# Attention: the rotation's sum and two normalisations' subtraction on Pool, and unread 512-column matmuls on TensorE

**Trace summary.** How to read it: one execution, slowest core, us unless ns; L and a number is a source line. 1 busy time by engine, 2 the same in 40 slices (tenths; PEclk the granted TensorE clock), 3 DMA queues, 4 the chain that set the end, 5 groups by cost and what they waited for, 6 DMA issues and landing times. The chain is left out here.

```text
span 518.9 us, 10055 instructions
## 1 busy us (share of the span) xinstructions
PE 400.9 (77%) x3128; PEld 327.8 (63%) x3128; DVE 356.2 (69%) x1148; ACT 257.4 (50%) x515; POOL 213.8 (41%) x268
## 2 busy tenths in 40 slices
PE   2451589998899966878887878796987889999810
PEld 1441378887798855656575656555576778888700
DVE  4898134546776758999999999774264654467846
ACT  2521236765555453756556565745644356555400
POOL 4487744573544311121224234042145557335522
PEclk9999999999999965999989898977898799999965
DMA  9612611113111018950000000001012121133131
GB/s 283 227 36 78 194 47 52 47 51 88 47 42 32 23 51 257 318 163 21 21 11 7 17 10 13 11 28 46 17 42 51 37 57 51 47 89 98 56 96 41
DMA packets 32690, 37.69 MB, mean 73 GB/s; under 512 B 4992, under 2 KB 27520, under 8 KB 32240
## 3 DMA queue, kind: packets, MB, share of 16 engines
q1 hardware_dynamic: 27632, 27.32, 17.5%
q0 software_dynamic: 4544, 9.35, 5.5%
q10 hardware_dynamic: 464, 0.38, 0.4%
HBM read 26.64 MB, written 20.36 MB: 91 GB/s over the span
## 5 line engine op out<-in xcount | busy, mean ns | idle before, releaser
L1157 ACT ACTIVATE stage<-ps 128x512 f32<-128x512 f32 x78 | 46.6, 597 | 94.6 <-PE ps L722 82.9
L1729 DVE TENSOR_REDUCE mx<-ps 128x4 f32<-128x1024 f32 x64 | 77.3, 1214 | 9.7 <-PE ps L834 9.1
L1211 ACT ACTIVATE stage<-ps 128x1024 f32<-128x1024 f32 x64 | 65.4, 1022 | 29.1 <-PE ps L845 28.2
L1619 DVE TENSOR_TENSOR ring_hi<-ps,ring_hi 128x512 fp32r<-128x512 f32 x78 | 53.9, 691 | 37.8 <-ACT ring_hi L1164 29.2
L745 PE MATMUL ps<-w_hl,ring_hi 128*128 x234 | 67.0, 354 | 1.0 <-DVE stage L1627 0.9
L1613 DVE TENSOR_TENSOR bx<-ps,bx 128x128 fp32r<-128x128 f32 x78 | 22.4, 287 | 65.5 <-ACT bx L1139 51.8
L499 POOL DMA_INDIRECT expert_y<-stage x39 | 38.9, 997 | 61.2 <-DVE stage L1627 60.9
L746 PE MATMUL ps<-w_hl,ring_hi 128*128 x312 | 62.0, 240 | 0.0
L499 POOL DMA_INDIRECT expert_y<-stage,arena x39 | 38.9, 996 | 55.8 <-DVE stage L1627 54.0
L480 POOL DMA_INDIRECT sorted_x<-rows,place_at x32 | 35.6, 1112 | 56.9 <-DVE place_at L1445 50.3
L746 PEld LDWEIGHTS ps<-w_hl,ring_hi 128*128 128x128 f32 x312 | 55.9, 197 | 0.0
(11 more groups left out here) (195 smaller groups left out, 1032.9 us busy)
## 6 DMA issues: line engine op xcount, KB each, us to landing
sorted_x<-fill SPq DMA_DIRECT2D x8, 1096.5 KB, 16.7
stage<-w SPq DMA_DIRECT2D x16, 256.0 KB, 6.9
y_got<-expert_y SPq DMA_DIRECT2D x24, 128.0 KB, 2.3
stage<-sorted_x SPq DMA_DIRECT2D x39, 64.5 KB
arena<-sorted_x SPq DMA_DIRECT2D x39, 64.5 KB
x_tok<-x SPq DMA_DIRECT2D x4, 256.0 KB, 5.0
sorted_x<-rows,place_at POOLq DMA_INDIRECT x64
stage<-sel SPq DMA_DIRECT2D x1, 1024.0 KB
```

The lines of the kernel that those rows point to most:

```text
L1157: act.activation(g_full[:, s, :], ps[:, H_BANK, :], ACT.Gelu).then_inc(g_done, 1)
L1211: act.activation(prob[:, 2 * v:2 * v + 2, :], ps[:, at:at + 2, :], ACT.Exp, scale=SCALE)\
L1619: vec.tensor_tensor(bg_lo[:, s, :, :].rearrange("p c n -> p (c n)"), ps[:, G_BANK, :], bg_hi[:, s, :, :].rearrange("p c n -> p (c n)").bit ...
L1729: vec.tensor_reduce(mx[:, t, :].rearrange("p (r g j) -> p r j g", r=2, g=2)[:, pair, 2 * jp:2 * jp + 2, :], ps[:, at:at + 2, :].rearrange( ...
```

**Timings so far.**

| | before |
|---|---|
| median of 3 runs | 524.6 us (517.86 to 525.63) |
| the profiled execution | 520.76 us |
| its span | 518.9 us |
| mean granted TensorE clock | 0.919 |
| TensorE busy | 400.9 us (77%), 3128 matmuls |
| VectorE busy | 356.2 us (69%) |
| ScalarE busy | 257.4 us (50%) |
| Pool busy | 213.8 us (41%) |

**Computes.**

```python
x = x + 0.5 * ffn(layernorm(x))       # x: 8 x 256 x 128, float32
x = x + attn(layernorm(x))
x = x + 0.5 * ffn(layernorm(x))
# attn: q, k, v = x @ w.T in 16 heads of 8; q and k rotated (t*cos + swapped*sin);
#       softmax(q k^T / sqrt(8)) v, then @ w_o.T
# ffn:  logits = x @ Wg + bg; the top 2 of 8 experts, weights softmax(top 2);
#       expert e: gelu(x @ W1[e] + b1[e]) @ W2[e] + b2[e]    (128 -> 512 -> 128)
#       layernorm(x + weighted sum) * gamma + beta
```

**Change tried.** Pool gets the sum of the rotation and the rounding of it into its high part (`rotated`), and the subtraction and scaling of the normalisation before attention (`att_apply`) and, for the units made in attention, of the one before the second expert layer (`pre_rstd`). VectorE loses them; its maxima of step 6 move ahead of the gating, and the subtraction that makes `gap` moves to the end of the gating. TensorE gets `keep_busy`: matmuls of 512 columns into a bank of PSUM that is free at that place, whose results nobody reads. Counted through the program there are 96 of them: 12 in blocks 1 and 2 of the first expert layer, 5 ahead of attention, 20 in its first batch, 6 in the second, 8 in each of the next five, and 13 in the last.

```diff
@@ -434,3 +434,3 @@
         def _(gp):
-            def att_rstd(i):
+            def att_apply(i):
@@ -441,2 +441,9 @@
                 gp.tensor_tensor(rstd[:, :], rstd[:, :], neg_half[:, 0:BT], ALU.pow).then_inc(rstd_ready, 1)
+                gp.wait_ge(rstd_ready, 2 * i + 2)
+                if i:
+                    gp.wait_ge(a_xt_filled, i)
+                for t in range(BT):
+                    op = gp.tensor_scalar(xn[:, t, :], x_tok[:, i * BT + t, :], mv[:, t, 0:1], rstd[:, t:t + 1],
+                                          ALU.subtract, ALU.mult)
+                op.then_inc(a_ln_done, 1)
@@ -449,2 +456,8 @@
                 gp.tensor_tensor(frstd[:, t], frstd[:, t], neg_half[:, 0:many], ALU.pow).then_inc(rstd_ready, 1)
+                if u >= FIRST_UNIT:
+                    gp.wait_ge(rstd_ready, 2 * u + 2)
+                    for c in range(first, first + many):
+                        op = gp.tensor_scalar(rows1[:, c, 0:D], x_tok[:, c, :], fmv[:, c, 0:1], frstd[:, c:c + 1],
+                                              ALU.subtract, ALU.mult)
+                    op.then_inc(ln_done, 1)
@@ -491,3 +504,9 @@
-            def low_rotated(b, p):
+            def rotated(b, p):
+                gp.wait_ge(sin_done, b + 1)
+                if b:
+                    gp.wait_ge(rot_ready, b)
+                gp.tensor_tensor(rot, t_cos, t_sin, ALU.add).then_inc(rot_sum, 1)
+                gp.wait_ge(rot_sum, b + 1)
+                gp.tensor_copy(rot_hi[:, p, :, :], rot).then_inc(rot_hi_done, 1)
                 gp.wait_ge(rot_hi_done, b + 1)
@@ -510,9 +529,9 @@
                 if i == 24:
-                    att_rstd(0)
+                    att_apply(0)
                 if i == 26:
-                    att_rstd(1)
+                    att_apply(1)
                 if i == 29:
-                    low_rotated(0, 0)
+                    rotated(0, 0)
                 if i == 31:
-                    low_rotated(1, 1)
+                    rotated(1, 1)
@@ -557,6 +576,6 @@
                 if more:
-                    low_rotated(b + 2, p)
+                    rotated(b + 2, p)
                 if norm:
                     post_rstd_of(b + 3)
-                    att_rstd(b + 3)
+                    att_apply(b + 3)
                 if 3 <= b < BATCH - 1:
@@ -606,3 +625,3 @@
             post_rstd_of(2)
-            att_rstd(2)
+            att_apply(2)
             for b in range(BATCH):
@@ -628,2 +647,6 @@
+            def keep_busy(bank, many):
+                for _ in range(many):
+                    pe.matmul(ps[:, bank, :], w1_hi[:, 0, 0:P], w1_hi[:, 0, :], start=True, stop=True)
+
             def transpose_x(u):
@@ -781,2 +804,4 @@
                         turn_rows(n0 + s + 1)
+                    if phase == 0 and 1 <= s < 3:
+                        keep_busy(Y_BANK, 4 * s)
                     if 1 <= s <= SLOTS:
@@ -848,5 +873,8 @@
+            def scores_owned(b, u):
+                pe.wait_ge(max_done, SU * b + u + 1)
+
             def scores_free(b, u):
-                pe.wait_ge(max_done, SU * b + u + 1)
+                scores_owned(b, u)
                 if u % 4 == 0:
@@ -869,4 +897,9 @@
                     pe.wait_ge(max_done, MAX_BUF + SU)
+                if v == 0:
+                    pe.wait_ge(exp_done, STEPS * b + v + 1)
+                    keep_busy(EXP_BANK, 8 if b == 0 else 3)
                 if scores_next:
                     scores_free(b + 1, v)
+                if b == 0 and v == 1:
+                    keep_busy(2, 4)
                 if v % 4 == 0:
@@ -942,2 +975,5 @@
                 step(b, p, 1, place_next)
+                if last:
+                    pe.wait_ge(max_done, MAX_BUF + SU * BATCH)
+                    keep_busy(Y_BANK, 2)
                 if tail:
@@ -950,2 +986,4 @@
                 step(b, p, 2, place_next)
+                if last:
+                    keep_busy(Y_BANK, 4)
                 if tail:
@@ -955,2 +993,4 @@
                     if tail:
+                        scores_owned(b + 1, 3)
+                        keep_busy(2 * (3 % MAX_BUF), 2)
                         pe.wait_ge(y_ready, 2 * b - 1)
@@ -959,2 +999,8 @@
                 if place_next:
+                    if b:
+                        scores_owned(b + 1, 4)
+                        keep_busy(2 * (4 % MAX_BUF), 1)
+                    else:
+                        pe.wait_ge(exp_done, STEPS * b + 4 + EXP_BUF)
+                        keep_busy(EXP_BANK, 8)
                     pe.wait_ge(qk4_ready, 4 * b + 8)
@@ -971,5 +1017,7 @@
                 if last:
-                    pe.wait_ge(max_done, MAX_BUF + SU * BATCH)
+                    keep_busy(Y_BANK, 2)
                     router(FIRST_UNIT + b - 2)
                 elif b >= 2:
+                    scores_owned(b + 1, 5)
+                    keep_busy(2 * (5 % MAX_BUF), 2)
                     pe.wait_ge(yt_ready, b)
@@ -991,2 +1039,4 @@
                     place_shifted(b + 1, q, 0)
+                else:
+                    keep_busy(M1, 2)
                 step(b, p, 6, place_next)
@@ -1077,2 +1127,3 @@
                 pe.wait_ge(y_done, SLOTS)
+                keep_busy(X_BANK, 5)
                 first_scores(SU - 1)
@@ -1343,13 +1394,2 @@
-            def norm_apply(dst, src, count, norm, i):
-
-                _, var_ready, rstd_ready = norm
-                vec.wait_ge(var_ready, i + 1)
-                vec.wait_ge(rstd_ready, 2 * i + 2)
-                for t in range(count):
-                    last = vec.tensor_scalar(dst(t), src(t), mv[:, t, 0:1], rstd[:, t:t + 1],
-                                             ALU.subtract, ALU.mult)
-                return last
-
-
             def x_tile(g, t, n):
@@ -1399,4 +1439,2 @@
                 vec.wait_ge(gate_steps, at.now())
-                vec.tensor_tensor(gap[:, first:first + many], top[:, 0:many, 1], top[:, 0:many, 0], ALU.subtract)\
-                    .then_inc(gap_ready, 1)
                 for t in range(many):
@@ -1414,2 +1452,4 @@
                                   picks[:, u % 2, 1, 0:many, :], ALU.add).then_inc(members_set, 1)
+                vec.tensor_tensor(gap[:, first:first + many], top[:, 0:many, 1], top[:, 0:many, 0], ALU.subtract)\
+                    .then_inc(gap_ready, 1)
@@ -1694,8 +1734,6 @@
-            def a_norm(b, stats_part=True, apply_part=True):
-                if stats_part:
-                    norm_stats(lambda t: x_tile(b, t, BT), BT, att_norm, b)
-                if apply_part:
-                    norm_apply(lambda t: xn[:, t, :], lambda t: x_tile(b, t, BT), BT, att_norm, b)\
-                        .then_inc(a_ln_done, 1)
+            def a_norm(b):
+                if b:
+                    vec.wait_ge(a_ln_done, b)
+                norm_stats(lambda t: x_tile(b, t, BT), BT, att_norm, b)
@@ -1708,2 +1746,4 @@
                 vec.wait_ge(qk_filled, b + 1)
+                if b:
+                    vec.wait_ge(rot_sum, b)
                 vec.tensor_tensor(t_cos, ps[:, bank, :].rearrange("p (m n) -> p m n", m=2),
@@ -1716,8 +1756,2 @@
                                   rope_sb[:, 1:2, :].broadcast_to([P, 2, SEQ]), ALU.mult).then_inc(sin_done, 1)
-                vec.wait_ge(sin_done, b + 1)
-                if not (isinstance(b, int) and b == 0):
-                    vec.wait_ge(rot_ready, b)
-                vec.tensor_tensor(rot, t_cos, t_sin, ALU.add).then_inc(rot_sum, 1)
-                vec.wait_ge(rot_sum, b + 1)
-                vec.tensor_copy(rot_hi[:, p, :, :], rot).then_inc(rot_hi_done, 1)
@@ -1772,7 +1806,5 @@
                     vec.wait_ge(x_done, 3)
-                    a_norm(2, apply_part=False)
+                    a_norm(2)
                 if place_next:
                     maxima(b + 1, 2)
-                if b == 0:
-                    a_norm(2, stats_part=False)
                 if tail:
@@ -1805,2 +1837,4 @@
                     rotate_sin(b + 2, p)
+                if place_next:
+                    maxima(b + 1, 6)
                 if b >= 2:
@@ -1810,4 +1844,2 @@
                     combine(b + 3, apply_part=False)
-                if place_next:
-                    maxima(b + 1, 6)
                 if norm:
@@ -1815,3 +1847,3 @@
                     vec.wait_ge(x_done, b + 4)
-                    a_norm(b + 3, apply_part=False)
+                    a_norm(b + 3)
                 if place_next:
@@ -1819,6 +1851,2 @@
                     negate(b + 1, 1)
-                if norm:
-                    a_norm(b + 3, stats_part=False)
-                if tail:
-                    pre_apply(FIRST_UNIT + b - 1)
                 if b == BATCH - 2:
@@ -1838,7 +1866,5 @@
                     vec.wait_ge(x_done, 2)
-                    a_norm(0, apply_part=False)
-                if s == 27:
-                    a_norm(0, stats_part=False)
-                    a_norm(1, apply_part=False)
+                    a_norm(0)
                 if s == 28:
+                    a_norm(1)
```

(2 more changed lines are left out.)

**Forecast.** The prediction took VectorE and TensorE as both close to their limit in attention, with a low clock at its start and end. 5 us from VectorE plus 8 us from the clock, 13 us, took 524.6 to 512 us, range 501 to 523.

**After the run.** Change in run time: +1.6%.

| | before | after |
|---|---|---|
| median of 10 runs | 522.27 us (517.86 to 525.63) | 529.52 us (528.51 to 532.74) |
| profiled execution, its span | 520.76 us, 518.9 us | 531.15 us, 529.3 us |
| mean granted TensorE clock | 0.919 | 0.935 |

The kernel became slower: ratio 1.0155, 95% interval 1.0114 to 1.0196.

The account below looks back on a forecast made before the run.

Parts of the forecast that it names:

- VectorE loses 2.1 us a batch, I take 0.9 of it: In attention, VectorE loses 12.6 us over about six batches, 2.1 a batch; 0.9 a batch is won, 5 us.
- the limit at 95%: In attention, unread matmuls take TensorE from 85% to about 95%, the limit before VectorE's 2.1 us are all won.
- the rotated values come 1 to 2 us later, which the placing matmuls should not notice: In attention, Pool delivers rotated values some 1 to 2 us later; placing matmuls, at a batch's end, should not notice.
- the clock gives 8 us net: At attention's start and end, low clock loses 5 and 5.1 us; twice that with neighbouring stretches, half won back: 8 us.
- The rival given in the prediction: Unread matmuls delay waited-for matmuls, clock falls anyway: half of 22 us on the path, 5 us won, 531 us; slower 0.06.

**Why the prediction was wrong.**

The forecast was 512 us, with 501 to 523 as its range: 5 us from VectorE's lighter batches and 8 us from the clock, taken off 524.6 us (the median of 10 runs was 522.3). The kernel took 529.5 us, 1.55% more than before. Neither of the two gains came, and a term put at nothing, the later rotated values, cost time.

**The main cause.** The rotation's sum and rounding on Pool, together with the new place of the step-6 maxima in VectorE's order, cost more than all the rest brings. With both undone in the changed kernel it took 523.6 us, a ratio of 0.9993 to the kernel before instead of 1.0155. Either one undone takes back most of it: 1.0026 with the old order, 1.0014 with all rotations on VectorE. Between the traces with and without the pair there are 7.5 us: 2.7 at the first rotations, 2.1 in batch 0, 3.0 in batches 1 to 7, and 0.3 the other way in the rest. Put alone into the kernel before, without the unread matmuls, the order costs nothing that can be seen (1.0004) and the rotations 0.4% (1.0043, interval from 1.0000). So inside the full change they lose as a pair. That either one nearly suffices is measured; why they don't add up is not settled, and no run has the pair without the normalisations on Pool.

**Step "VectorE loses 2.1 us a batch, I take 0.9 of it": the removal was right, the gain was not.** VectorE's busy time fell by 15.5 us in all, but batches 1 to 6 went from 134.0 to 133.5 us, 0.1 us a batch, and batch 7 got longer by 1.7 us. The freed time became waits: from 240 to 330 us VectorE's grew from 2.7 to 9.6 us, 1.8 us a batch. It waited 1.16 us a batch for Pool's reciprocal root, with nothing in between since the maxima had moved, and up to 0.7 us at a time for scores. Small operations of VectorE stood still until Pool's operation ended (0.63 us for a cast of four columns), which the kernel before had too, at another operation. TensorE's waits for the maxima fell only from 6.5 to 5.2 us. Nor did TensorE become the limit at 95%, as the forecast had it: it was busy 87%.

The normalisations on Pool are not the loss where the unread matmuls hold the clock, but no gain either. With the rotations and the order undone, batches 1 to 6 took 129.0 us against 134.0 with the unread matmuls alone, and batch 7 took 26.6 against 22.1; the totals were 0.9993 and 1.0007 of the kernel before. Alone in the kernel before the normalisations cost 0.8% (526.6 us, ratio 1.0077).

**Step "the rotated values come 1 to 2 us later, which the placing matmuls should not notice": wrong.** It looked at the batches alone. The first two rotations are made beside the last blocks of the first expert layer, where Pool's order has a scatter in front that waits for a block's output. The sum started at 156.69 us, 4 us after its input. VectorE waited 2.65 us for it, TensorE 1.24 and 0.27 us, and TensorE's clock fell behind that, from 1.00 to 0.50. Blocks 31 to 33 took 9.8 us instead of 7.1, and 7.1 again with those two rotations on VectorE; that kernel took 528.1 us, so this is a smaller part of the loss. From 180 to 420 us the placing matmuls too waited 2.0 us in all for Pool.

**Step "the clock gives 8 us net": the clock came, the time did not.** At the start of attention the granted clock went from 0.50 to 0.79, near its end from 0.83 to 0.89, over the whole kernel from 0.905 to 0.937 on average. But the kernel before with the 96 unread matmuls alone ran at 0.947 and took 521.5 us, ratio 1.0007 (0.9961 to 1.0053). Two readings fit. One is that VectorE, busy 93% of batches 1 to 6, set the pace there: they took 134 us at a clock of 0.99 as at 0.94. The other is that the unread matmuls cost on the path about what the clock gave. Without them, executions of the kernel before with a higher clock were the shorter ones: the quarter with 0.911 and more took 520.1 us on average, the quarter with 0.899 and less 525.9. In the trace with the unread matmuls alone batch 0 took 21.9 us against 24.4, but the entry of attention 13.9 against 13.0 us from the last block and the start to block 4 76.9 against 75.2 (in kernels without them that start took 74.6 to 77.0, so the last difference is not clear). No run separates the two readings. The forecast valued a low clock by the time that TensorE is slow and took half of that as won, without a reading of where TensorE is waited for.

**The rival given in the prediction** (unread matmuls in front of waited-for work, 531 us) had nearly the right time by luck: it put the loss on the unread matmuls, and without them the changed kernel took 531.8 us, no less.

**What to carry to other kernels.**

Before moving work to an engine with idle time, look at what stands in front of it in that engine's order, and at what the relieved engine does next: busy time that is removed ahead of a wait only makes the wait longer. A filler between asking another engine for a result and using it (here one maximum in the 1.2 us of Pool's root) is worth something, so look for it before reordering. Test the parts of a change apart and together: here the kernel stood at 0.9993 of the time before with neither of two pieces, at 1.0026 and 1.0014 with one of them, and at 1.0155 with both.

Read a gain in one stretch of a pipeline together with the stretch behind it: 5 us less in batches 1 to 6 stood beside 4.5 us more in batch 7. And look at where the profiled execution lies among the others before a few us between two traces are explained.

**What the runs showed of the hardware.**

- Small VectorE operations can take as long as the Pool operation beside them: the 2-column subtraction of the gap took 1,186 ns on average beside Pool's 128x512 subtraction, and 0.15 us after it was moved to the end of the gating. A cast of four columns went from 170 ns to 0.63 us beside Pool's rounding and to 1.23 us beside its subtraction. The cost had moved, not gone.
- One program on one core ran at mean granted clocks from 0.886 to 0.921 in 63 executions, and the time went with it: 525.9 us on average in the quarter with the lowest clocks, 520.1 in the quarter with the highest.
- Work taken off another engine can come with a slightly lower clock of TensorE, its own program nearly unchanged: 0.905 on average in the kernel before, 0.895 with the normalisations on Pool (10 executions) and 0.895 with all that the change moves and no unread matmuls (4). With the order alone (0.904) or the rotations alone (0.902) nothing clear is seen. No run changed the clock alone.
- 46 more unread matmuls in six batches (TensorE's matmuls in that stretch went from 1,205 to 1,251) came with 7 us more busy time of TensorE and a stretch as long as before.
